# Causal attention: the scores of eight heads as two 64-row tiles of four heads each

### What is the reference?

```python
def _L1_xattn_ref(query, key, value):        # key = value = ctx; 16 heads of 16 values each
    # SCALE = 16 ** -0.5, one chunk of 128 keys
    scores = einsum('bhqd,bhkd->bhqk', q, kj) * SCALE
    scores = where(k_idx > q_idx, -inf, scores)
    p = exp(scores - max(scores)); out = einsum('bhqk,bhkd->bhqd', p / sum(p), v)
...
x = x + tanh(g_xattn[0]) * _L0_xattn_ref(_layernorm(x), ctx, mask, mask, ...)
x = x + tanh(g_ffn[0]) * _L0_ffn_ref(_layernorm(x), ...)
x = x + tanh(g_xattn[1]) * _L1_xattn_ref(_layernorm(x), ctx, ctx)
x = x + tanh(g_ffn[1]) * _L1_ffn_ref(_layernorm(x), ...)      # 8 experts, top 2
```

### Which lines change?

The masks are made for four heads instead of eight: mask v keeps the rows of head v and of head v + 4. Each half then has four masked copies, made by ScalarE (1), GpSimd (1) and VectorE (2; for the first batch 3). The rows 0 to 63 of a copy hold head v and the rows 64 to 127 head v + 4. The score matmul of bank q contracts over the 64 rows of its own tile only, with the same 512 columns of `kz`. Both causal matmuls of a half are issued ahead of the two score matmuls. The number of matmuls and of their columns stays the same.

```diff
+    ROWS = 2
+    NV = P // ROWS // D1
-    c_head = nc.inline_tensor((np.arange(P)[:, None] // D1 == np.arange(P // D1)[None]).astype(np.float32),
+    c_head = nc.inline_tensor((np.arange(P)[:, None] // D1 % NV == np.arange(NV)[None]).astype(np.float32),
...
-        KA, KG = 3, 2
-        kz = flat_k[:, 0:2 * FC * NH2 * P].rearrange("p (a c v s) -> p a c v s", a=2, c=FC, v=NH2)
+        KA, KG = 1, 1
+        kz = flat_k[:, 0:2 * FC * NV * P].rearrange("p (a c v s) -> p a c v s", a=2, c=FC, v=NV)
...
-                for v in range(KA + KG if b else KA, NH2):
+                for v in range(KA + KG if b else KA, NV):
                     last = dve.tensor_scalar(kz[:, b % 2, :, v, :], kt, head_of[:, v:v + 1], None, ALU.mult)
...
-                for q in range(2):
+                for q in range(ROWS):
                     pe.matmul(PS[:, 2 * hf + q, :], ident_b[:, :], causal_b[:, :, :].rearrange("p a s -> p (a s)"),
                               start=True, stop=False)
-                    mm = pe.matmul(PS[:, 2 * hf + q, :], qt[:, b % 2, hf, :],
-                                   kz[:, b % 2, hf, 4 * q:4 * q + 4, :].rearrange("p v s -> p (v s)"),
-                                   start=False, stop=True)
+                for q in range(ROWS):
+                    rows = slice(P // ROWS * q, P // ROWS * (q + 1))
+                    mm = pe.matmul(PS[:, 2 * hf + q, :], qt[rows, b % 2, hf, :],
+                                   kz[rows, b % 2, hf, :, :].rearrange("p v s -> p (v s)"), start=False, stop=True)
```

More of the change, by code:

```diff
@@ L84, in gated_cross_attention_blocks @@
         causal_b = sb("causal_b", [P, 4, P], bf16)
-        head_of = sb("head_of", [P, P // D1])
+        head_of = sb("head_of", [P, NV])
         iota_e = sb("iota_e", [P, NB * NE])
```

### What did one profiled run look like?

One profiled execution on the slowest core, in us unless ns is written; L12 is line 12 of the kernel. 1 busy time (PEld: TensorE's weight loads), 2 busy tenths in 40 slices (PEclk: granted clock), 3 DMA queues, 4 the chain that ended last, 5 costly groups with the idle time before them and its releaser, 6 DMA issues.

```text
span 387.8 us, 6624 instructions
## 1 busy us (share of the span) xinstructions
PE 322.3 (83%) x2404; PEld 172.0 (44%) x2434; DVE 295.0 (76%) x608; ACT 199.5 (51%) x288; POOL 120.3 (31%) x180
## 2 busy tenths in 40 slices
PE   2257689999999998999658586989999788999994
PEld 1112254444445444444346353556556653444441
DVE  2738755777777879966999868788878478878886
ACT  7212255657586664676546427767674524323231
POOL 2872413151534223442337945233332000000000
PEclk9999689999999999999889989999999999999998
DMA  6478574759387000051000020000000000000000
GB/s 185 163 180 233 134 194 136 185 184 217 103 209 187 11 2 5 4 162 57 2 1 2 0 108 0 2 2 3 2 2 0 2 1 0 15 14 14 15 27 27
DMA packets 34728, 27.04 MB, mean 70 GB/s; under 512 B 2904, under 2 KB 34024, under 8 KB 34440
## 3 DMA queue, kind: packets, MB, share of 16 engines
q1 hardware_dynamic: 34696, 26.62, 24.6%
HBM read 19.14 MB, written 8.20 MB: 70 GB/s over the span
## 4 chain that ended last, share of the span: by engine, by line
PE 53%; DVE 20%; issue 7%; POOL 7%; DMA 6%; ACT 4%; SPq 1%; ACTq 0%; DVEq 0%; POOLq 0%
PE PS L1120 13%; PE PS L1303 12%; PE PS L1103 6%; PE PS L1075 5%; PE PS L1222 4%; DMA maxima<-mrows 3%; DVE m L902 3%; DVE qst L903 3%; DVE recip_z L758 2%; PE PS L1250 2%; PE PS L1346 2%; DMA qk_rows<-parts 2%; DVE amax L860 1%; POOL rstd L376 1%; DVE m L742 1%
## 5 line engine op out<-in xcount | busy, mean ns | idle before, releaser
L742 DVE TENSOR_REDUCE m<-PS 128x2 f32<-128x512 f32 x128 | 84.3, 687 | 34.8 <-PE PS L1075 32.8
L527 ACT ACTIVATE wide<-PS 128x1024 f32<-128x1024 f32 x64 | 65.4, 1023 | 39.1 <-PE PS L1103 38.4
L1075 PE MATMUL PS<-kst,qst 128*128 128x512 bf16 x108 | 46.6, 439 | 9.1 <-DMA kst<-qk_rows 5.1
L1103 PE MATMUL PS<-qst,kst 128*128 128x256 bf16 x256 | 39.0, 276 | 4.7 <-DMA qst<-maxima 3.6
L1120 PE MATMUL PS<-wide,vz 128*32 128x256 f32 x512 | 40.9, 391 | 2.3 <-DVE m L742 1.0
L689 ACT ACTIVATE hr<-hr 128x512 f32<-128x512 f32 x32 | 20.2, 630 | 40.1 <-DVE hr L968 40.1
L1120 PE MATMUL PS<-wide,oz 128*32 128x256 f32 x512 | 39.4, 379 | 0.0
L1222 PE MATMUL PS<-kst,nat 128*128 128x512 f32 x64 | 33.6, 607 | 0.6 <-issue 0.2
L1303 PE MATMUL PS<-w1f,xt 128*128 128x512 f32 x64 | 32.8, 594 | 0.0
L1303 PE MATMUL PS<-w2f,xt 128*128 128x512 f32 x64 | 32.7, 592 | 0.0
L1075 PEld LDWEIGHTS PS<-kst,qst 128*128 128x128 bf16 x128 | 12.4, 98 | 44.0 <-DVE m L742 33.8
(11 more groups left out here) (143 smaller groups left out, 568.6 us busy)
## 6 DMA issues: line engine op xcount, KB each, us to landing
qst<-qk_rows SPq DMA_DIRECT2D x8, 512.0 KB, 4.3
kst<-qk_rows SPq DMA_DIRECT2D x16, 256.0 KB, 5.7
qk_rows<-parts SPq DMA_DIRECT2D x8, 384.0 KB, 2.8
qk_rows<-parts SPq DMA_DIRECT2D x8, 256.0 KB, 3.1
qk_rows<-parts SPq DMA_DIRECT2D x8, 128.0 KB, 3.0
gate_mask<-in_mask_rows SPq DMA_DIRECT2D x1, 1024.0 KB, 8.7
w1f<-in_w_t SPq DMA_DIRECT2D x1, 1024.0 KB, 7.9
w2f<-in_w_t SPq DMA_DIRECT2D x1, 1024.0 KB, 9.7
```

Of the source, the lines that this page charges most:

```text
L527: act.activation(prob[:, u % 4, :], PS[:, bank:bank + 2, :].rearrange("p a f -> p (a f)"), ACT.Exp, scale=SCALE0).then_inc(S["prob_ready"], 1)
L742: dve.tensor_reduce(m32[:, tt, :, pr], PS[:, k % 2, :].rearrange("p (e s) -> p e s", e=2), AX.X, ALU.max, negate=True).then_inc(S["s_max"], 1)
L1075: pe.matmul(PS[:, k % 2, :], qst[:, z, pr, tt * P:(tt + 1) * P], kst[:, z, pr, :, :].rearrange("p e s -> p (e s)"), start=True, stop=True)\
L1103: mm = pe.matmul(PS[:, 2 + 2 * (u % 2) + st, e * F:(e + 1) * F], kst[:, z, pr, e, st * P:(st + 1) * P], qst[:, z, pr, :], start=True, stop ...
```

### How fast was the old version?

| | |
|---|---|
| median of the runs | 390.31 us |
| profiled execution, its span | 387.8 us |
| PE busy | 322.3 us (83%) |
| DVE busy | 295.0 us (76%) |
| ACT busy | 199.5 us (51%) |
| POOL busy | 120.3 us (31%) |
| L1222, score matmuls of the causal attention | 64 records, 33.6 us busy |
| L902, row maxima | 16, 19.5 us busy, idle before 10.7 us, waiting for L1222 |
| L903, subtraction | 16, 19.6 us busy |

### What happened to the run time?

New time over old: 0.9881, so faster.

The changed kernel takes 384.35 us (median of 4 runs, 382.76 to 385.82) against 389.12 us for the kernel before (4 runs): ratio 0.9881, 95% interval 0.9837 to 0.9925, so 1.2% or 4.8 us faster. In all ratios here, runs over 1.5% longer than the fastest run of the same kernel are left out as slow ones. The profiled execution has a span of 383.4 us and took 385.19 us.

A forecast was written before the change was run, and what follows sets the result against it. The causal attention's chain of waits was taken as the bound. Its turn falls from 18.53 to about 16.5 us, 8.0 us over eight batches; less 0.5 us, the gain is 7.5 us, giving 382.8 us, range 379.5 to 387.0.

The forecast's parts named there:

- the overlap of the two 64-row tiles: Causal attention score matmuls: the two 64-row tiles run side by side, saving 0.86 us per half, 1.7 us in a turn.
- Carrying the overlap over from column tiles to row tiles: Score matmuls: row tiles were taken to overlap in full, as the values matmuls' column tiles do (1.08 instead of 3.4 us).
- the pair of tiles: Scores of one half in the causal attention: one pair instead of two, 0.86 us less.
- this 0.2 us: Score matmuls: cost of each turn from full array to tiles, in 16 halves, counted only if row tiles do not overlap.
- The row on which I built the full overlap: Values matmuls in the profile before: 32 records of 128 columns take 1.08 us, against 3.4 us one after the other.
- The case in which tiles don't overlap: Score matmuls: strongest way to a slower kernel, 0.2 us per turn to tiles outweighs the copies, about 391.5 us.
- The copies: Masked copies in the causal attention: VectorE's one less saves about 0.3 us a turn; ScalarE's and GpSimd's lie off the chain.
- The experts just start earlier: Experts, after the causal attention: they were to start earlier, with no other change named.
- My 0.5 us for waits that turn up elsewhere: Outside the predicted chain: 0.5 us taken off the 8.0 us gain for new waits, leaving 7.5 us.

### Why was the prediction right, and which term was off?

I had predicted 382.8 us within 379.5 to 387.0 us and a chance of 0.84 for faster by over 1%. The kernel took 384.35 us and 384.76 us in two sets of runs, 1.2% less than before. The direction, the mechanism and the range held; the size didn't. I had counted 7.5 us of gain from 390.31 us, and the gain was 4.8 us from 389.12 us. That the time came out only 1.6 us above the forecast is in part luck: one more run of the kernel before moved its median down by 1.2 us.

**The main cause is the overlap of the two 64-row tiles.** Before, the scores of one half were two full float32 matmuls in a row, 0.86 us each in the chain of waits; after, the two 64-row matmuls together take 1.06 to 1.08 us. With all eight masked copies kept and only the matmuls cut to their 64 rows, the kernel took 384.88 us, ratio 0.9878, the whole gain as far as the runs can tell (in the chain of waits it was 1.30 us of the 1.56 us that two batches save). With everything of the change in place but both matmuls on the same 64 rows, so that they couldn't run side by side, it took 392.45 us, ratio 1.0049, and the scores of a half took 1.91 us.

**Carrying the overlap over from column tiles to row tiles held.** I took it from the values matmuls, which run in four column tiles, and put it at full. With the pair of tiles issued twice, the second pair added 0.86 us for what would be 1.72 us one after the other, so the overlap is full. This agrees with the Trainium skill, "TensorE: Matmul & The Clock Gate", Part 3, which says that small matmuls on different row groups run at the same time.

**The term that was mis-sized is the pair of tiles, 1.06 us instead of 0.86 us.** I let each half save one matmul of 0.86 us. It saves about 0.65 us, because about 0.2 us is paid each time TensorE goes from the full causal matmuls to the tiles: the first pair takes 1.06 us, the second right behind it 0.86 us, and the same surplus, 1.91 against 1.72 us, is there when the tiles run in turn. I had named just this 0.2 us, but only in the case where the tiles don't overlap; it is due in both. The Trainium skill, "TensorEngine Tiling (Array Packing)", Key Properties, says that a change of tiling mode drains TensorE. The measured 0.2 us is in keeping with it, and so is the late start of the first tile's weight load, ahead of which no weights are loaded for 0.42 us; what the array does in that time no trace shows. So a turn of the chain of waits, which repeats every two batches, fell from 18.53 to 16.97 us and not to 16.5 us, and the causal attention gained 6.2 us in the traces, not 8.0.

**This surplus could have been read before the change.** The row on which I built the full overlap has it: 32 value matmuls in four column tiles would take 3.4 / 4 = 0.86 us if the overlap cost nothing, and they took 1.08 us, or 1.01 us in the chain. The two transposes right behind them take 0.37 us, the next two 0.22 us:

```profile
263.18 1.01 PE PS L1265 x32
264.19 0.37 PE PS L1204 x2
264.56 0.22 PE PS L1206 x2
```

I read that as about 0.15 us on the way into column tiles and 0.15 us on the way out; no run changed these two by themselves.

**The case in which tiles don't overlap was added up wrong.** I had named it the strongest way to a slower kernel, at about 391.5 us. Its own terms, 0.2 us in 16 halves against 0.3 us of copies in each of four turns, give 390.3 + 3.2 - 1.2 = 392.3 us; with only the eight halves that the chain passes through, they give 390.7 us. With both matmuls on the same rows the kernel took 392.45 us.

**The copies were judged about right.** One copy less on VectorE was to give 0.3 us in a turn, those on ScalarE and GpSimd nothing. With the four copies alone and full matmuls, the turn was 18.27 us, 0.26 us less, and the kernel took 388.78 us, ratio 0.9996 (0.9959 to 1.0034), so that the 1.0 us of four turns can't be told from nothing in the times.

**"The experts just start earlier" missed.** They started 7.8 us earlier in the trace, but the stretch from the last weighing of values to the end took 84.2 us instead of 80.8 us. TensorE's granted clock was at its lower level, 1.2 GHz, in 301 to 305 us and 308 to 315 us, and again so in a second trace (84.3 us). In the trace of the kernel before it was 2.4 GHz in this part. My 0.5 us for waits that turn up elsewhere stood in for this, too small and of another kind.

**What stays open is how much of that belongs to the change, and what brings it about.** With 16 extra matmuls put into TensorE's idle time before the experts, two traces had no low clock there and 81.3 and 81.1 us in that stretch, but the times moved little: 383.8 us in the mean of ten runs against 384.4 us, with ratios 0.9863 (0.9838 to 0.9888) and 0.988 (0.9843 to 0.9916), which overlap. With all eight masked copies kept and only the matmuls cut to 64 rows, the kernel kept its clock there in its one trace, without any fill; with the four copies alone and full matmuls it lost it. The gain of 4.8 us in the times is 1.4 us below the 6.2 us of the stage. The mean clocks of the single runs bear on this. Over 37 runs of the kernel before the mean granted clock was 0.975, over ten of the changed kernel 0.961. Among those 37 runs, one with a clock lower by 0.01 took 0.9 us longer (slope of a straight line through them), so I estimate 1.3 us for the difference of 0.014, close to the missing 1.4 us. That the clock takes it is therefore likely, and not proven: no run held the clock fixed, and what brings the fall about stays open.

### What carries over to other kernels?

Where heads of a few values are kept apart by zeroed rows, most rows of the array multiply zeros (112 of 128 here): cut the contraction to 64 rows and issue the two tiles back to back into different banks, and a pair costs one matmul plus the change from the full array to tiles. Put all full-array matmuls ahead of the tiles, since each such change cost 0.2 us here, a quarter of what the overlap of one pair saves. Where a kernel has tiles already, read its price from them first. Fewer copies on engines off the chain gave nothing that could be measured; price a change by one turn of the chain of waits, and then look at the clock of the stage behind it, too.

### What did the runs show of the hardware that I had not expected?

- A 64-row matmul record is as long as a 128-row one (589 ns least, against 590 ns), and the change from the full array to 64-row tiles costs 0.2 us, once per change, whether the tiles then overlap (1.06 us against 0.86 us) or not (1.91 us against 1.72 us). About 0.1 us of it is a first record of 693 ns in place of 589 ns, and the rest a later start.
- TensorE's granted clock falls at different places in runs of almost the same code. Over 37 single runs of the kernel before its mean over the span was 0.956 to 0.987, over ten of the changed kernel 0.954 to 0.973. The two traces of the changed kernel have the fall at the same two places at the start of the experts, the second of them while TensorE is busy without a pause (5.00 of 5 us from 310 to 315 us), and from the last weighing to the end they take 3.4 and 3.5 us longer than the kernel before.
